# Decoder layer with top-2 experts: rows gathered by slot owner and added in memory, output bias per tile, last norms in groups of four

### What does this kernel compute?

```python
def reference(x, ctx_1024, mask, qkv_w, proj_w, proj_b, slopes, Wq, Wk, Wv, Wo, router_w, w1, b1, w2, b2):
    ...
    def _L0_ffn_ref(hidden_states, router_w, w1, b1, w2, b2):   # 2048 tokens x 256, 8 experts, hidden size 1024
        x = hidden_states
        router_logits = jnp.einsum('bth,eh->bte', x, router_w)
        topk_values, topk_indices = jax.lax.top_k(router_logits, TOP_K)           # TOP_K = 2
        topk_weights = jax.nn.softmax(topk_values.astype(jnp.float32), axis=-1).astype(x.dtype)
        h1 = jax.nn.gelu(jnp.einsum('bth,efh->btef', x, w1) + b1, approximate=False)
        expert_outputs = jnp.einsum('btef,ehf->bteh', h1, w2) + b2
        topk_expert_outputs = jnp.take_along_axis(expert_outputs, topk_indices[..., None], axis=2)
        return jnp.sum(topk_expert_outputs * topk_weights[..., None], axis=2)
    x = _layernorm(x + _L0_attn_ref(x, qkv_w, proj_w, proj_b, slopes))            # causal, 16 heads of 16
    x = _layernorm(x + _L0_xattn_ref(x, ctx_1024, mask, Wq, Wk, Wv, Wo))          # 1601 context rows
    x = _layernorm(x + _L0_ffn_ref(x, router_w, w1, b1, w2, b2))
    return x
```

### What does the change do?

- Instead of being scattered to slots, the normed rows are stored in token order (`xnD`), and a second time in `sumD`, which starts the sum. These stores are issued during the second norm, tile by tile; an extra block of 128 rows takes the padding slots.
- The owner of each slot (a token number) is computed from one-hot matrices of the slot number's low 7 bits (`OL`) and its block (`OH`), by 32 matmul products that sum into a bank, and the slot's gate by 32 more.
- Each block of 128 slots is gathered from `xnD` by its owners, up to four tiles ahead.
- Each tile's output gets its expert's bias and its slots' gates on VectorE and is added into `sumD` by an indirect transfer with an add. Each of the 46 adds is issued after the one before has landed.
- After the last add, `sumD` is loaded in four groups of four token tiles, and the last norm is computed by group, its scaling on ScalarE.

The core of the diff (new semaphores, small tiles and the integer ramps on GpSimd are left out):

```diff
+NBLK = NSLOT // P
+ROWS = N + P
+XSLOTS = 4
+ROUND = 12582912.0
...
-        XS = sb("XS", [P, 2, HB2, C])
+        XS = sb("XS", [P, XSLOTS, HB2, C])
         XST = sb("XST", [P, 2, CT, SB])
         HID = sb("HID", [P, 2, FT, SB])
+        YB = sb("YB", [P, HB2, C])
         YS = sb("YS", [P, 2, HB2, C])
-        YG = sb("YG", [P, 4, C])
...
-        xsD = nc.dram_tensor("xsD", [NSLOT, C], F32).ap()
-        ysD = nc.dram_tensor("ysD", [NSLOT, C], F32).ap()
+        xnD = nc.dram_tensor("xnD", [ROWS, C], F32).ap()
+        sumD = nc.dram_tensor("sumD", [ROWS, C], F32).ap()
...
-            sp.wait_ge(s_tr, TT + 1)
-            sp.wait_ge(s_zero2, 1)
-            sp.dma_start(xsD.rearrange("(p s) c -> p s c", p=P),
-                         YG[:, 0:1, :].to_broadcast([P, NSLOT // P, C])).then_inc(s_zslot, 16)
+            sp.wait_ge(s_blank, 1)
+            for rows_ in (xnD, sumD):
+                sp.dma_start(rows_[N:ROWS, :], blank[:, :]).then_inc(s_xnd, 16)
+            for t in range(TT):
+                sp.wait_ge(s_xn, TT + t + 1)
+                for rows_ in (xnD, sumD):
+                    sp.dma_start(rows_[t * P:(t + 1) * P, :], X[:, t, :]).then_inc(s_xnd, 16)
...
-                if i == 0:
-                    sp.wait_ge(s_disp, 16 * 2 * TT)
-                sp.dma_start(XS[:, b, :, :], xsD[i * SB:(i + 1) * SB, :].rearrange("(j p) c -> p j c", p=P)).then_inc(s_xs[b], 16)
...
+                if i >= 2:
+                    sp.wait_ge(s_yrd, (i - 1) * HB2)
+                sp.dma_start(b2E[:, b, :], b2[bass.ds(e, 1), :].to_broadcast([P, C])).then_inc(s_w2[b], 16)
+            for i in range(NTILES):
                 load_tile(i)
-                store_tile(i - 2)
-            store_tile(NTILES - 2)
-            store_tile(NTILES - 1)
+            sp.wait_ge(s_add, 16 * HB2 * NTILES)
+            for g in range(TT // 4):
+                sp.dma_start(AT[:, 4 * g:4 * g + 4, :],
+                             sumD[4 * g * P:4 * (g + 1) * P, :].rearrange("(t p) c -> p t c", p=P)).then_inc(s_fin[g], 16)
             for t in range(TT):
-                sp.wait_ge(s_xn, 2 * TT + t + 1)
+                sp.wait_ge(s_outn, t + 1)
                 sp.dma_start(out[t * P:(t + 1) * P, :], X[:, t, :]).then_inc(s_out, 16)
             sp.wait_ge(s_out, 16 * TT)
...
-            pool.wait_ge(s_zslot, 16)
-            pool.wait_ge(s_slot, 1)
-            pool.wait_ge(s_xn, 2 * TT)
-            for t in range(TT):
-                for k in range(2):
-                    pool.indirect_dma_start(xsD[:, :], bass.IndirectOffsetOnAxis(ap=slot[:, k, t:t + 1], axis=0),
-                                            X[:, t, :], None).then_inc(s_disp, 16)
-            for b in range(2):
-                pool.wait_ge(s_yst[b], 16 * ((NTILES + 1 - b) // 2))
-            for n in range(2 * TT):
-                if n >= 4:
-                    pool.wait_ge(s_mix, n - 3)
-                pool.indirect_dma_start(YG[:, n % 4, :], None, ysD[:, :],
-                                        bass.IndirectOffsetOnAxis(ap=slot[:, n % 2, n // 2:n // 2 + 1], axis=0)).then_inc(s_yg[n % 4], 16)
...
+            def gather(i):
+                for j in range(HB2):
+                    blk = i * HB2 + j
+                    pool.indirect_dma_start(XS[:, i % XSLOTS, j, :], None, xnD[:, :],
+                                            bass.IndirectOffsetOnAxis(ap=owner[:, blk:blk + 1], axis=0)).then_inc(s_xs[i % XSLOTS], 16)
+            pool.wait_ge(s_xnd, 16 * 2 * (TT + 1))
+            pool.wait_ge(s_idx, 1)
+            for i in range(XSLOTS):
+                gather(i)
+            for i in range(NTILES):
+                if i + XSLOTS < NTILES:
+                    pool.wait_ge(s_xst, i + 1)
+                    gather(i + XSLOTS)
+                for j in range(HB2):
+                    blk = i * HB2 + j
+                    if blk:
+                        pool.wait_ge(s_add, 16 * blk)
+                    pool.wait_ge(s_ysv, blk + 1)
+                    pool.indirect_dma_start(sumD[:, :], bass.IndirectOffsetOnAxis(ap=owner[:, blk:blk + 1], axis=0),
+                                            YS[:, i % 2, j, :], None, compute_op=ALU.add).then_inc(s_add, 16)
...
-            pe.wait_ge(s_g, 1)
-            for t in range(TT):
-                mm = pe.transpose(B[t // 4][0:E, (t % 4) * P:(t % 4 + 1) * P], G[:, t, :], idf[:, :])
-            mm.then_inc(s_gt, 1)
-            pe.wait_ge(s_gts, 4)
-            for t in range(TT):
-                if t >= 2:
-                    pe.wait_ge(s_acc0, t - 1)
-                pe.matmul(O[t % 2][:, 0:C], GT[:, t * P:(t + 1) * P], b2S[:, :], start=True, stop=True).then_inc(s_b2, 1)
-            pe.wait_ge(s_acc0, TT)
+            for n in range(2 * TT):
+                if n % 8 == 0:
+                    pe.wait_ge(s_hot, n // 8 + 1)
+                mm = pe.matmul(B[0][:, 0:NBLK], OL[:, n, :], OV[:, 0, n, :], start=(n == 0), stop=(n + 1 == 2 * TT))
+            mm.then_inc(s_own1, 1)
+            pe.wait_ge(s_gtv, 1)
+            for n in range(2 * TT):
+                mm = pe.matmul(B[1][:, 0:NBLK], OL[:, n, :], OV[:, 1, n, :], start=(n == 0), stop=(n + 1 == 2 * TT))
+            mm.then_inc(s_own2, 1)
+            pe.wait_ge(s_idx, 1)
+            pe.wait_ge(s_gateS, 1)
...
-                pe.wait_ge(s_xs[b], 16 * (i // 2 + 1))
+                pe.wait_ge(s_xs[i % XSLOTS], 16 * HB2 * (i // XSLOTS + 1))
...
-                        pe.wait_ge(s_ysv, (i - 1) * HB2 + j + 1)
+                        pe.wait_ge(s_yrd, (i - 1) * HB2 + j + 1)
...
+            def normalize(g):
+                act.wait_ge(s_nF, g + 1)
+                for t in range(4 * g, 4 * g + 4):
+                    act.activation(X[:, t, :], AT[:, t, :], ACT.Identity, bias=varF[:, 5, t:t + 1],
+                                   scale=varF[:, 4, t:t + 1]).then_inc(s_outn, 1)
             save_rows(0)
             for i in range(NTILES):
...
                     ins.then_inc(s_gelu, 1)
                 if i + 1 < NTILES:
                     save_rows(i + 1)
-            for t in range(TT):
-                root(2 * TT + t)
+            for g in range(TT // 4):
+                cols = slice(4 * g, 4 * g + 4)
+                act.wait_ge(s_varF, g + 1)
+                act.activation(varF[:, 1, cols], varF[:, 0, cols], ACT.Sqrt).then_inc(s_sdF, 1)
+                if g:
+                    normalize(g - 1)
+            normalize(TT // 4 - 1)
...
+            dve.wait_ge(s_aux, 8)
+            glink(dve.tensor_scalar(hi0[:, :, :], chosen[:, :, :], 1.0 / P, -(P // 2 + 0.5) / P, ALU.mult, ALU.add))
+            glink(dve.tensor_scalar(hi1[:, :, :], hi0[:, :, :], ROUND, None, ALU.add))
+            glink(dve.tensor_scalar(hi[:, :, :], hi1[:, :, :], -ROUND, None, ALU.add))
+            glink(dve.scalar_tensor_tensor(out=lo[:, :, :], in0=hi[:, :, :], scalar=-float(P), in1=chosen[:, :, :],
+                                           op0=ALU.mult, op1=ALU.add))
+            hiN = hi[:, :, :].rearrange("p k t -> p (k t)").unsqueeze(2)
+            loN = lo[:, :, :].rearrange("p k t -> p (k t)").unsqueeze(2)
+            for k in range(2):
+                own_, tok = slice(k * TT, (k + 1) * TT), tokens[:, :].unsqueeze(2).to_broadcast([P, TT, NBLK])
+                glink(dve.tensor_tensor(OH[:, own_, :], hiN[:, own_, :].to_broadcast([P, TT, NBLK]),
+                                        seatHi[:, :].unsqueeze(1).to_broadcast([P, TT, NBLK]), ALU.is_equal))
+                glink(dve.tensor_tensor(OV[:, 0, own_, :], OH[:, own_, :], tok, ALU.mult))
+                for q in range(2):
+                    eight = slice(k * TT + 8 * q, k * TT + 8 * q + 8)
+                    dve.tensor_tensor(OL[:, eight, :], loN[:, eight, :].to_broadcast([P, 8, P]),
+                                      seatLo[:, :].unsqueeze(1).to_broadcast([P, 8, P]), ALU.is_equal).then_inc(s_hot, 1)
...
-            for t in range(TT):
-                dve.wait_ge(s_b2, t + 1)
-                dve.tensor_tensor(AT[:, t, :], O[t % 2][:, 0:C], X[:, t, :], ALU.add).then_inc(s_acc0, 1)
-            dve.wait_ge(s_acc0, TT)
+            dve.wait_ge(s_own1, 1)
+            glink(dve.scalar_tensor_tensor(out=empty[:, :], in0=B[0][:, 0:NBLK], scalar=0.0,
+                                           in1=spare[:, :].to_broadcast([P, NBLK]), op0=ALU.is_equal, op1=ALU.mult))
+            dve.scalar_tensor_tensor(out=owner[:, :], in0=B[0][:, 0:NBLK], scalar=-1.0, in1=empty[:, :],
+                                     op0=ALU.add, op1=ALU.add).then_inc(s_idx, 1)
+            dve.tensor_tensor(OV[:, 1, :, :], OH[:, :, :],
+                              gate2[:, :, :].rearrange("p k t -> p (k t)").unsqueeze(2).to_broadcast([P, 2 * TT, NBLK]),
+                              ALU.mult).then_inc(s_gtv, 1)
+            dve.wait_ge(s_own2, 1)
+            dve.tensor_copy(gateS[:, :], B[1][:, 0:NBLK]).then_inc(s_gateS, 1)
+            dve.wait_ge(s_gateS, 1)
             for i in range(NTILES):
```

(117 more changed lines are left out.)

9 lines of the change are left out of this document (removed).

### What did one profiled run look like?

The page is one execution under the profiler, slowest core; times in us unless marked ns, Lnnn a source line. Parts: engine busy times, 40 slices in busy tenths (PEclk is TensorE's granted clock), DMA queues, the critical chain, the costliest instruction groups (busy, mean ns, idle before and its releaser), DMA issues.

```text
span 2413.0 us, 34121 instructions
## 1 busy us (share of the span) xinstructions
PE 1915.3 (79%) x10020; PEld 996.1 (41%) x10020; DVE 1425.2 (59%) x2550; ACT 1166.9 (48%) x2280; POOL 303.5 (13%) x532
## 2 busy tenths in 40 slices
PE   6738999999999998558888888888755688888860
PEld 2423333333333332324333333333234577777750
DVE  6328998998989991548888878788154000000016
ACT  1111777777777777113777767677710211111110
POOL 5112222322222312000000000000003100000013
PEclk9865999999999999766999999999975798889885
DMA  6420001000100100030000000100004433333332
GB/s 228 137 87 1 22 23 38 28 23 30 36 23 25 39 4 1 0 110 12 29 25 31 22 32 21 33 20 18 1 1 159 155 131 131 131 131 131 131 97 83
DMA packets 82958, 143.64 MB, mean 60 GB/s; under 512 B 11124, under 2 KB 60941, under 8 KB 80573
## 3 DMA queue, kind: packets, MB, share of 16 engines
q1 hardware_dynamic: 79498, 133.16, 16.2%
q0 software_dynamic: 3296, 8.54, 1.1%
HBM read 105.87 MB, written 35.14 MB: 58 GB/s over the span
## 4 chain that ended last, share of the span: by engine, by line
PE 58%; DVE 17%; DMA 8%; issue 7%; SPq 3%; ACT 3%; POOL 3%; DVEq 0%; POOLq 0%; ACTq 0%
PE banks L796 16%; PE banks L786 14%; PE banks L748 10%; PE banks L945 8%; DMA XS<-xsD 6%; DVE CM L1140 5%; PE banks L859 2%; PE banks L933 2%; PE banks L702 2%; ACT XT L998 2%; DVE wset L1147 2%; DVE skip L1147 2%; DVE CM L1143 1%; POOL xsD L681 1%; POOL YG L688 1%
## 5 line engine op out<-in xcount | busy, mean ns | idle before, releaser
L998 ACT ACTIVATE XT<-banks 128x512 f32<-128x512 f32 x1240 | 671.5, 600 | 367.3 <-PE banks L786 257.2
L748 PE MATMUL banks<-oper 52*128 52x512 f32 (+1 forms) x2048 | 719.6, 448 | 113.0 <-DVE CM L1140 58.2
L786 PE MATMUL banks<-oper 54*128 54x512 f32 x1856 | 692.7, 456 | 41.3 <-ACT XT L998 20.3
L1140 DVE TENSOR_REDUCE CM<-banks 128x1 f32<-128x804 f32 x512 | 486.7, 991 | 132.5 <-PE banks L748 132.4
L786 PEld LDWEIGHTS banks<-oper 54*128 54x128 f32 x1856 | 316.7, 187 | 415.2 <-ACT XT L998 250.0
L748 PEld LDWEIGHTS banks<-oper 52*128 52x128 f32 x2048 | 345.0, 197 | 341.1 <-DVE CM L1140 192.5
L998 ACT ACTIVATE late<-banks 128x512 f32<-128x512 f32 x616 | 337.5, 600 | 110.3 <-PE banks L786 93.4
L796 PE MATMUL banks<-XT,VS 128*32 128x512 f32 x2480 | 338.1, 617 | 2.6 <-ACT XT L998 1.4
L1297 DVE COPY YS<-banks 128x256 f32<-128x256 f32 x46 | 19.5, 424 | 456.7 <-PE banks L945 456.7
L1053 ACT ACTIVATE HID<-banks,b1E 128x256 f32<-128x256 f32 x184 | 77.3, 471 | 267.6 <-PE banks L933 267.6
L945 PE MATMUL banks<-W,HID 128*128 128x256 f32 x736 | 199.3, 439 | 0.0
(11 more groups left out here) (174 smaller groups left out, 1577.0 us busy)
## 6 DMA issues: line engine op xcount, KB each, us to landing
W<-in_w1T_dram SPq DMA_DIRECT2D x23, 1024.0 KB, 7.2
W<-in_w2T_dram SPq DMA_DIRECT2D x23, 1024.0 KB, 5.8
oper<-kD SPq DMA_DIRECT2D x32, 256.0 KB
oper<-kxD SPq DMA_DIRECT2D x32, 208.0 KB
xsD<-YG SPq DMA_DIRECT2D x1, 5888.0 KB, 19.1
XS<-xsD SPq DMA_DIRECT2D x23, 256.0 KB, 6.9
ysD<-YS SPq DMA_DIRECT2D x23, 256.0 KB, 6.1
qD<-parts SPq DMA_DIRECT2D x8, 512.0 KB, 2.8
```

Of the source, the lines that this page charges most:

```text
L748: mm = pe.matmul(slot[:, n * QB:n * QB + ch], QO[64 * g:64 * g + M_ROWS, c2, col:col + P], KO[64 * g:64 * g + M_ROWS, c2, k0:k0 + ch], sta ...
L786: pe.matmul(bank, KO[64 * g:64 * g + S_ROWS, c, b * P:(b + 1) * P], QO[64 * g:64 * g + S_ROWS, c, q0:q0 + QB], start=True, stop=True).then ...
L998: act.activation(PT[(c * plan.nu + u) % PRING], S[(c * plan.nu + u) % SBANKS], ACT.Exp).then_inc(A.exps, 1)
L1140: dve.tensor_reduce(CM[:, a, b:b + 1], slot.rearrange("p (n k) -> p n k", n=2)[:, :, 0:ch], AX.XY, ALU.max).then_inc(A.freed, 1)
```

### How long did it take before?

| what | value |
| --- | --- |
| time, median of 3 runs | 2447.13 us (2441.9 to 2448.28) |
| time of the profiled execution: its span | 2413.0 us |
| PE busy | 1915.3 us (79%) |
| DVE busy | 1425.2 us (59%) |
| ACT busy | 1166.9 us (48%) |
| POOL busy | 303.5 us (13%) |
| both weight loads of the 23 tiles | 1024 KB each, 7.2 and 5.8 us to landing |
| store of one tile's rows, `ysD<-YS` | 256 KB, 6.1 us to landing |
| DMA from 1880 to 2340 us | 60.24 MB, mean 131 GB/s, up to 229 GB/s in a slice |

### What was predicted before the run?

The prediction took TensorE's work, transfers and serial adds to hold the tiles at 16 us each. Savings of 10 (start), 78 (tiles) and 49 (tail) summed to 137 us, giving 2310 us, range 2275 to 2365.

### What happened to the run time?

| | before | after |
| --- | --- | --- |
| time, median | 2447.7 us (4 runs, 2441.9 to 2449.8) | 2273.1 us (4 runs, 2253.0 to 2284.4) |
| profiled execution, span | 2413.0 us | 2282.7 us |
| matmul for the slots' order to first transposes | 50.5 us | 39.9 us |
| first transposes to last matmul (23 tiles) | 445.7 us, 19.4 a tile | 332.0 us, 14.4 a tile |
| last matmul to end | 78.1 us | 32.0 us |

(Launches more than 1.5% above the fastest of the same kernel in their session are left out of every ratio.) The three stretches that the change touches save 10.6 + 113.7 + 46.1 = 170.4 us between the two profiles.

The account below looks back on a forecast made before the run.

Parts of the forecast that it names:

- the start: Before the first tile: with one-hot products replacing 32 scatters, first transposes come at about 1879 us, 10 us less.
- the tail: After the last matmul: last add about 6 us, loads overlapped with grouped norms about 23; 29 us, 49 less.
- the tile term: Expert layer's 23 tiles: gathering four tiles ahead removes the XS wait; 16 us a tile, 368 in all, 78 less.
- TensorE's own work: In the tiles: with gaps gone and faster second layers, TensorE alone would need 14.5 to 16.8 us a tile.
- traffic: In the tiles: weights, bias, gather and add move about 3 MB a tile, 13 us at the highest rate seen.
- the chain of serial adds: In the tiles: two adds in a row, each 1 us issue and about 5 landing, take about 12 us.
- The rival: In the tiles: serial adds take 12 us each under weight traffic, tile stretch 552 us, total 2494 us; slower: 0.05.

### Why the prediction had the direction right and the size too small

It forecast 137 us less (2310 us, 2275 to 2365) as 10 from the start, 78 from the tiles and 49 from the tail. The profiles show 10.6, 113.7 and 46.1 us. The time fell by 174.6 us to 2273.1 us. The step that failed is the tile term: 16 us a tile were forecast, 14.4 were measured, and that makes some 36 of the 37 us of the miss.

**The main cause.** TensorE no longer waits for each tile's rows, and so keeps its full clock. In the kernel before it waited over 3 us ahead of nearly every tile, 65.7 us in all, and then mostly ran the transposes and most of the second layer at half clock, 44.0 us more in all: 20.5 us a tile where it was slowest, 19.4 on average. After, the period is 14.25 us, the bare work of TensorE at 2.4 GHz (6.9 + 6.9 + 0.4 us). Loading the rows earlier in the kernel before, with nothing else changed, gave 112.4 of the 113.7 us. Putting a pause of 3.1 us back into the kernel after gave 462.7 us for its 332.0, and the second layer took 9.6 us again; a pause of 1.5 us left it at 7.07 us and gave 372.6. The Trainium skill, page "TensorE: Matmul & The Clock Gate", section "Part 1: The HAM clock gate", says that the half rate is the default state and that activity releases it. The traces agree in this much: after the 3.1 us pause the second layer begins slow and the first layer behind it is at full pace.

**Start: right.** Slots' owners from one-hot products instead of 32 scatters: 10.6 us less for the 10 forecast. The terms held too: 64 passes took 13.9 us each round (13.8 from the router's row), the first transposes came 39.9 us after the order's matmul (about 40 forecast).

**Tiles: the term that failed.** The forecast gave the range of TensorE's own work as 14.5 to 16.8 us a tile and said that the second layer would run fast more often, which is what happened. It then moved the period to 16 us for two limits that did not bind. One was traffic: about 3 MB a tile at 229 GB/s, taken as the highest rate seen before. That was a mean over slices of 11.5 us; in slices of 7.25 us the same trace reaches 344 GB/s, with slices near 0 between, and in slices of 11.5 us the kernel after reaches no more than 247. And a rate that was reached is not a ceiling: after, the mean was 194 GB/s from 2000 to 2100 us and slices of 7.25 us reached 311; with two more copies of the first layer's weights loaded a tile, slices reached 405 GB/s at a mean of 287. The Trainium skill, page "Perfetto Trace Analysis", section "Roofline", puts the 16 DMA engines of a core at about 435 GB/s together; the 405 GB/s agree with that, and 229 would have been half of it. And the sum of 13 us lay below 14.5 anyway: two stretches that overlap do not add, the longer one sets the period.

The other limit was the chain of serial adds, 12 us a tile by forecast. The adds were no faster than that: 5.4 us of landing in the median and up to 10.2, and 36 of the 46 adds were issued only when the one before had landed, so that a tile's two adds, one behind the other, filled about 14 of its 14.25 us. But only GpSimd waited for them: with plain scatters in place of the adds the tiles took 333.5 us, and with a tile's two adds in flight together 333.5 too, though GpSimd's waits for adds fell from 137.0 to 24.1 us. At the true 14.4 us a tile the forecast would have read 78 + 36 = 114 us from the tiles, a total of 173 us less and 2274 us.

**Tail: nearly right.** 46.1 us less for the 49 forecast. The last add landed 7.4 us after the last matmul (6 forecast), loads and norms took 24.6 us (23 forecast). The grouped norms alone are worth 11.8 us of it: with the old norms the tail was 43.8 instead of 32.0 us. The rest is that the first sums were back 11.3 us after the last matmul, where the 32 gathers had taken 45.

**The rival did not come.** To be slower, the kernel would have needed 46 adds of 12 us each in a row on the path. Under weight traffic an add took 5.4 us to land in the median and 10.2 at most, and a tile's two adds, about 14 us together, just fitted into its 14.25 us. By these numbers there was little room left for slower adds; no run shows where they begin to set the period.

**The range.** Its lower end was 2275 us, 2 us over the result. 14.5 us a tile, the forecast's own lower bound, gives 2276 us with the other terms as forecast: the range stopped where that bound stood and left nothing for the part ahead of the change, which alone put the order's matmul anywhere from 1838.7 to 1893.7 us in the profiles. The four launches of the kernel after ran from 2253.0 to 2284.4 us, so which side of 2275 their median fell on was partly luck; that the tiles took 14.4 us and not 16 was not. A range that held this should have begun near 2250.

### What carries over to other kernels?

When an engine waits a few us in every turn of a loop, look at what runs right behind the wait: if the same instructions are slower there than elsewhere, the wait costs its length and the slow stretch, here nearly twice its length in most tiles (5.9 us for a pause of 3.1). For the period of a pipelined loop take the longest stream, not a compromise between streams, and take the highest rate of a quiet trace as a rate that was reached, no more; it also depends on how long the slices are over which it is a mean (229 GB/s in 11.5 us, 344 in 7.25 us, the same trace). If an in-order queue carries both prefetches and results, count how far the prefetch must be ahead to clear the results: three buffers here; with two the tiles took 496.9 us, longer than before the change.

### What did the runs show of the hardware that was not expected?

The half clock at the end of the cross-attention. All kernels run the same code there. In 12 of the 14 profiles TensorE's granted clock falls to half between some 1695 and 1740 us, while TensorE is busy: in six of them it stays at half to the end of the attention, in the other six it is back at full for a part of what is left. The kernel before shows nothing of it, and with the adds in pairs the clock falls only at 1750 us, for the last 10 us or so of the attention. Busy times by stretch (columns: stretch, us, then busy us and count of PE, PEld, DVE, ACT and POOL, granted clock PEclk as a share of 2.4 GHz, DMA share, GB/s), before and then after:

```profile
1700.00:1740.00 40.00, 33.82 (x193) 10.32 (x192) 0.68 (x2) 32.26 (x63) 0.00 (x0) 1.00 0.00 1
```

```profile
1700.00:1740.00 40.00, 36.09 (x131) 10.33 (x123) 5.36 (x11) 20.47 (x40) 0.00 (x0) 0.56 0.00 1
1740.00:1780.00 40.00, 37.44 (x118) 9.46 (x118) 0.00 (x0) 20.10 (x40) 0.00 (x0) 0.50 0.00 0
```

The larger busy time at 0.50 is no more work: 118 matmul passes stand against 193. In the kernel after the order's matmul came 40.1 us later than in the kernel before. Of these, 9.3 us were there before the clock fell, when the last of VectorE's 512 score reductions of the cross-attention began (1704.0 against 1694.7 us), 27.5 came from there to the attention's last matmul (1781.3 against 1744.5), and 3.3 behind it. Over all profiles the order's matmul came between 1838.7 and 1893.7 us; the latest is the one with two XS buffers, whose clock fell late, near 1740 us, but whose first score reduction had come at 1105.6 us against 1071.8 in the kernel before, with a granted clock of 0.76 against 0.85 from 800 to 1200 us. So a second place of this drift lies ahead of the cross-attention. The time of an execution follows its mean clock: the kernel after took 2284.4, 2282.0, 2264.2 and 2253.0 us at 0.886, 0.888, 0.899 and 0.907. Why the clock falls there, and why not always, was not tried and stays open. Because of this drift two spans should not be subtracted here; the stretches can be.

The add of an indirect transfer costs GpSimd time as well: 1.58 us an issue against 0.99 us without the add, for the same 128 rows.
